# Eight cores: 64-row tiles per head, a key stack loaded through an image in memory, 512-column context pieces, and a list scheduler in place of a paced order

### What does this kernel compute?

```python
def cross(x, context, mask=None):            # three of these, 1601 keys each
    q, k, v = layernorm(x) @ Wq, ctx_norm(context) @ Wk, ctx_norm(context) @ Wv   # 16 heads of 8
    scores = einsum('bqhd,bkhd->bhqk', q, k) * hd ** -0.5
    attn = softmax(where(mask, scores, -inf) if mask is not None else scores)
    return x + einsum('bhqk,bkhd->bqhd', attn, v) @ Wo + bo

x = proto_experts(x, cond, ctx)              # L0
x = cross(gated_self(x, cond), ctx); x = mlp(x)     # L1
x = masked_cross(self_attention(x), ctx, mask); x = mlp(x)   # L2
x = cross(ada_ln(x, cond), ada_ln(ctx, cond))       # L3
```

### What does the change do?

- A head of a pair is now a tile of 64 rows: maxima and scores multiply rows 0 to 63 or 64 to 127 alone. `q_stack` holds one copy of the queries, and scores take 8 matmuls of 128 columns where there were 4 of 256. The two heads of a pair write to different banks.
- The six products of the keys are stored one by one to an image in memory, each as soon as its part is there; two loads of 48 partitions bring the stack back. The split of the keys works on pieces of 1024 columns in place of 401.
- Context steps (turns, keys, values) work on 512 columns in place of 1024.
- `plan` keeps a model of the engines' clocks, with a duration for each kind of step, and takes each time the step that can begin earliest, with ranks for ties.
- The Newton steps of all norms are on VectorE (six were on GpSimd); the mask is made at the start.

```diff
--- before.py
+++ after.py
...
 PRODUCTS = ((0, 0), (1, 0), (2, 0), (0, 1), (1, 1), (0, 2))
-PRODUCT_ROWS = (0, 8, 16, 24, 40, 48)
-MAXROW, MAXPARTS = 32, 2
+PRODUCT_ROWS = (8, 16, 24, 32, 40, 48)
+MAXROW, MAXPARTS = 0, 2
 MAXROWS = MAXPARTS * GP
...
-ON_POOL = ((3, 0), (4, 0), (6, 0), (6, 1), (7, 0), (7, 1))
+
+
+
+
+PIECE = 512
+CTX_PIECES = -(-CT * 128 // PIECE)
 PROTO_TURNS = -(-CT * T // TURN)
 
 
-
-AS_MAXIMA = {"spread": 1, "project": 3, "mlp_out": 3, "query": 2.5, "self_keys": 2.5}
-SHARE = 3.0
-
-NORM_SLOTS = 6
-
-SELF_PACE = 2
-
-WAITED_MAXIMA = 3
-
-
-def plan():
-
-    steps = []
+PE_US = {"turn": 0.11, "query": 0.24, "self_keys": 0.24, "self_values": 0.24, "stack": 0.7, "self_stack": 1.4,
+         "max": 0.1, "self_max": 0.15, "neg": 0.07, "scores": 0.25, "values": 0.45, "spread": 1.0, "o_turn": 0.11,
+         "project": 0.24, "hidden": 0.9, "mlp_out": 0.9, "ctx_turn": 0.45, "ctx_keys": 0.87, "ctx_values": 0.9,
+         "gates": 0.46, "biases": 1.4, "take": 0}
+READ_US = {"turn": 0.3, "query": 0.6, "self_keys": 0.6, "self_values": 0.34, "stack": 0.6, "self_stack": 1.6,
+           "max": 0.48, "self_max": 0.61, "neg": 1.1, "scores": 0.95, "spread": 0.5, "o_turn": 0.3, "project": 0.25,
+           "hidden": 1.2, "mlp_out": 0.25, "ctx_turn": 0.6, "ctx_keys": 1.2, "ctx_values": 0.6, "gates": 0.5,
+           "biases": 0.5, "take": 0.4}
+TILE_FORM = {"max": "rows", "self_max": "rows", "scores": "rows", "values": "columns"}
+FORM_GAP, HOP = 0.1, 0.12
+NEWTON = 3
+SPLIT_US, NEG_US, NORM_US, TABLE_US = 0.65, 0.8, 1.3, 1.3
+KEYS_US, KEY_SPLIT_US, RESCALE_US = 14.0, 12.0, 5.0
...
-            at = [("self_max", u, s, g, j) for j in range(GP)]
+            maxima += [("self_max", u, s, g, jj, par) for jj in range(GP // 2) for par in range(2)]
         else:
-            at = [("max", u, s, g, j, par, c) for j in range(GP) for c in range(CHUNKS) for par in range(2)]
-        maxima.append(((u, s, g), at + [("neg", u, s, g)]))
-    pending = []
-    done = set()
+            maxima += [("max", u, s, g, j, par, c) for j in range(GP) for c in range(CHUNKS) for par in range(2)]
+        maxima.append(("neg", u, s, g))
+        scored += [("scores", u, s, g, t) for t in range(TILES[u])]
+        summed += [*(("values", u, s, g, t) for t in range(TILES[u])), ("take", u, s, g)]
...
+    def needs(step):
+
+        kind, at = step[0], step[1:]
...
+        if kind in ("max", "self_max"):
+            keys = [("self_stack", at[0], s) for s in range(HALVES)] if kind == "self_max" else [("keys", at[0])]
+            return [("stack", *at[0:3]), *keys]
+        if kind == "scores":
+            return [("neg", *at[0:3])]
+        if kind == "values":
+            n = jobs.index(at[0:3])
+            before = [("take", *jobs[n - 1])] if n and at[3] == 0 else []
+            made = ([("self_values", at[0], s) for s in range(HALVES)] if at[0] in SELF_UNITS
+                    else [("ctx_values", at[0], CTX_PIECES - 1)]) if at[3] == 0 else []
+            return [("scores", *at), *before, *made]
...
+    def buffers(step):
+
+        if step[0] in RING_READER:
+            return ring_ends[0]
+        if step[0] == "scores":
+            n = SCORES_AT[step]
+            made = summed_at[n - 2] if n >= 2 else None
+            if made is not None and made not in ended:
+                return None
+        return turn_ends[0] if step[0] in TURN_STEPS else 0.0
...
+    def start(step):
+
+        if any(need not in ended for need in needs(step)):
+            return None
+        free = buffers(step)
+        if free is None:
+            return None
+        ready = max([free, *(ended[need] + HOP for need in needs(step))])
+        if step[0] == "neg":
+            ready = max(ready, now["dve"] + NEG_US + HOP)
+        if step[0] in ("take", "ctx_split", "ctx_ratio", "add_bias"):
+            return max(ready, now["pe"])
+        gap = FORM_GAP if form[0] != TILE_FORM.get(step[0], "whole") else 0.0
+        return max(now["pe"] + gap, ready)
 
     def emit(step):
...
+
+        steps.append(step)
+        kind, at = step[0], step[1:]
+        begin = start(step)
+        if kind in ("ctx_split", "ctx_ratio", "add_bias"):
+            us = {"ctx_split": KEY_SPLIT_US, "ctx_ratio": RESCALE_US, "add_bias": 8.0}[kind]
+            now["pool"] = max(now["pool"], begin) + us
+            ended[step] = now["pool"]
+            if kind == "ctx_split":
+                ended["keys", at[0]] = now["pool"] + KEYS_US
+            return
+        if kind == "neg":
+            now["dve"] += NEG_US
+        end = begin + PE_US[kind]
+        if kind != "take":
+            now["pe"], form[0] = end, TILE_FORM.get(kind, "whole")
+        if kind == "values":
+            ended[step] = end
...
+        now[by] = max(now[by], end + HOP) + us
+        done = now[by]
+        if kind in RING_READER:
+            ring_ends.pop(0)
+            ring_ends.append(done)
+        elif kind in TURN_STEPS:
+            turn_ends.pop(0)
+            turn_ends.append(done)
+        if kind in ("query", "self_keys"):
+            now["dve"] = max(now["dve"], done + HOP) + SPLIT_US
+            done = now["dve"]
+        if kind in ("project", "mlp_out"):
+            e = (BLOCK_OF_UNIT if kind == "project" else BLOCK_OF_MLP)[at[0]] + 1
+            if e < len(BLOCKS):
+                now["dve"] += NORM_US
+                ended["norm", e, at[1]] = now["dve"]
...
+    while any((any(chains), maxima, scored, summed, extras, bias_steps)):
+        options = []
+        for n, at in enumerate(chains):
             if at:
...
+                options.append((0, n, at))
+        if summed:
+            options.append((1, 0, summed))
+        if scored:
+            options.append((3, 0, scored))
+        if maxima:
+            options.append((1 if maxima[0][0] == "neg" else 2, 1, maxima))
+        if bias_steps:
+            options.append((4, 0, bias_steps))
+        if extras and (extras[0][1] is None or extras[0][1] in ended):
+            due = now["pe"] - last_extra[0] > EXTRA_PACE
+            options.append((-1 if due else 5, 0, extras))
+        found = []
+        for rank, n, at in options:
+            step = at[0][0] if at is extras else at[0]
+            begin = start(step)
+            if begin is not None:
+                us = PE_US.get(step[0], 0.05)
+                idle = now[readers[step[0]]] - us - HOP if step[0] in readers else 0.0
+                found.append((begin, rank, begin, begin + us, step, at))
+        found.sort(key=lambda option: option[0:2])
+        spare = [option for option in found if option[5] is extras and (option[1] < 0 or all(
+            option[3] <= other[0] + SLACK_US for other in found if other is not option))]
+        rest = [option for option in found if option[5] is not extras]
+        chosen = (spare or rest or found)[0]
+        step, at = chosen[4:6]
+        at.pop(0)
+        if at is extras:
+            last_extra[0] = chosen[2]
+        emit(step)
...
-        q_stack = sb("q_stack", [128, PAIRS, 2, T], BF16)
+        q_stack = sb("q_stack", [128, PAIRS, T], BF16)
...
-        k_scr = nc.dram_tensor("k_scratch", [3, 128, NC], BF16, kind="Internal").ap()
+        k_images = [nc.dram_tensor(f"k_image{u}", [len(PRODUCTS), 2 * HD, PAIRS, NCP], BF16, kind="Internal").ap() for u in STACK_OF]
...
 
-                sp.wait_ge(k_parts_ready, CHUNKS * (n + 1))
-                sp.dma_start(k_scr.rearrange("a p n -> p a n"), k_parts[:, :, 0:NC]).then_inc(k_stored, 16)
+                for part in range(3):
+                    if part == 0:
+                        turn_is_read(sp, last_of("ctx_keys", u))
+                    else:
+                        sp.wait_ge(k_parts_ready, 2 * n + part)
+                    for product, (_, of_key) in enumerate(PRODUCTS):
+                        if of_key == part:
+                            dst = k_images[n][product].rearrange("h a n -> a h n")
+                            sp.dma_start(dst, k_parts[:, part, :]).then_inc(k_stored, 16)
...
-                sp.wait_ge(k_stored, 16 * (n + 1))
+                sp.wait_ge(k_stored, 16 * len(PRODUCTS) * (n + 1))
                 for par in range(2):
-                    for (_, part), at in zip(PRODUCTS, PRODUCT_ROWS):
-                        p = 64 * par + at
-                        src = k_scr[part].rearrange("(a s d) n -> s d a n", s=2, d=HD)[par]
-                        sp.dma_start(stack(u)[p:p + HD, :, 0:NC], src).then_inc(k_loaded, 16)
-
-                sp.wait_ge(k_loaded, 16 * STACK_LOADS[u])
+                    p = 64 * par + PRODUCT_ROWS[0]
+                    sp.dma_start(stack(u)[p:p + HD * len(PRODUCTS)].rearrange("p a n -> p (a n)"),
+                                 k_images[n][:, par * HD:(par + 1) * HD].rearrange("m d a n -> m d (a n)")).then_inc(k_loaded[u], 16)
...
+
             def ctx_split(step):
 
-                _, u, c = step
-                at = slice(c * MXW, min((c + 1) * MXW, NC))
```

(146 more changed lines are left out.)

210 lines of the change are left out of this document (98 added, 112 removed).

### What did one profiled run look like?

The page is one execution under the profiler, slowest core; times in us unless marked ns, Lnnn a source line. Parts: engine busy times, 40 slices in busy tenths (PEclk is TensorE's granted clock), DMA queues, the critical chain, the costliest instruction groups (busy, mean ns, idle before and its releaser), DMA issues.

```text
span 557.7 us, 12291 instructions; the slowest of 8 cores (546.7 to 557.7 us)
## 1 busy us (share of the span) xinstructions
PE 444.0 (80%) x4866; PEld 288.5 (52%) x4866; DVE 321.8 (58%) x825; ACT 306.7 (55%) x428; POOL 87.4 (16%) x143
## 2 busy tenths in 40 slices
PE   0899796677678888788747768798897889888986
PEld 0557675545434545555435446455564556555554
DVE  4273356653486868631135438678885587668810
ACT  0331335555225666668525554566568766866585
POOL 5634006630000042220000000600002002200000
PEclk9999877968678999979856689899999999999999
DMA  7950000455100004450000000055500000000000
GB/s 196 321 173 0 1 0 1 122 61 71 17 0 2 2 1 121 74 109 26 1 2 0 2 1 1 10 128 68 65 2 3 1 1 2 1 2 2 7 2 6
DMA packets 7783, 22.41 MB, mean 40 GB/s; under 512 B 926, under 2 KB 3551, under 8 KB 7154
## 3 DMA queue, kind: packets, MB, share of 16 engines
q1 hardware_dynamic: 7728, 21.62, 17.8%
HBM read 17.79 MB, written 3.82 MB: 39 GB/s over the span
## 4 chain that ended last, share of the span: by engine, by line
PE 57%; DVE 12%; ACT 10%; DMA 10%; issue 6%; POOL 4%; SPq 1%; ACTq 0%
PE ob L1077 14%; PE ring L1034 12%; PE st L1056 11%; DMA k_stack<-k_scratch 6%; DVE chunk_max L1492 5%; PE st L782 5%; ACT probs L1288 3%; DMA ctx_rows<-in_ctx 2%; PE st L808 2%; PE ring L782 2%; PE st L816 1%; ACT q_stack L1281 1%; PE ob L921 1%; PE st L799 1%; PE ring L844 1%
## 5 line engine op out<-in xcount | busy, mean ns | idle before, releaser
L1492 DVE TENSOR_REDUCE chunk_max<-ring 128x1 f32<-128x401 f32 (+1 forms) x384 | 197.5, 567 | 60.9 <-PE ring L1034 55.3
L1288 ACT ACTIVATE probs<-st 128x1024 f32<-128x1024 f32 (+1 forms) x172 | 174.3, 1023 | 69.1 <-PE st L1056 67.8
L1034 PE MATMUL ring<-k_stack,q_stack 128*128 128x401 bf16 (+1 forms) x384 | 111.8, 345 | 14.3 <-DMA k_stack<-k_scratch 5.4
L1077 PE MATMUL ob<-probs,v_ones 128*16 128x128 f32 (+1 forms) x2752 | 112.9, 284 | 9.3 <-ACT probs L1288 4.4
L1056 PE MATMUL st<-q_stack,k_stack 128*128 128x256 bf16 (+1 forms) x624 | 94.9, 276 | 3.0 <-ACT q_stack L1281 1.1
L1077 PEld LDWEIGHTS ob<-probs,v_ones 128*16 128x16 f32 (+1 forms) x2752 | 62.6, 98 | 51.9 <-issue 32.3
L1056 PEld LDWEIGHTS st<-q_stack,k_stack 128*128 128x128 bf16 (+1 forms) x624 | 58.4, 99 | 29.4 <-issue 9.8
L1034 PEld LDWEIGHTS ring<-k_stack,q_stack 128*128 128x128 bf16 x384 | 29.7, 98 | 51.3 <-issue 39.4
L746 POOL TENSOR_TENSOR kf<-kf,k_parts 128x401 f32<-128x401 f32 (+1 forms) x12 | 11.4, 951 | 228.5 <-ACT k_parts L1146 228.5
L1281 ACT ACTIVATE q_stack<-ring 8x512 bf16<-8x512 bf16 x40 | 23.5, 588 | 25.1 <-PE ring L1049 24.7
L782 PE MATMUL st<-parts,const_bits 128*128 128x128 bf16 x336 | 29.6, 259 | 5.6 <-DVE parts L1519 3.4
(11 more groups left out here) (189 smaller groups left out, 518.8 us busy)
## 6 DMA issues: line engine op xcount, KB each, us to landing
k_stack<-k_scratch SPq DMA_DIRECT2D x36, 200.1 KB
k_scratch<-k_parts SPq DMA_DIRECT2D x3, 1200.8 KB, 5.3
main_weights<-in_weights_main SPq DMA_DIRECT2D x1, 2304.0 KB, 22.0
const_bits<-in_const_bits SPq DMA_DIRECT2D x1, 1536.0 KB, 26.5
k_stack<-in_weights_proto SPq DMA_DIRECT2D x1, 1408.0 KB, 17.5
k_stack<-in_weights_sequence SPq DMA_DIRECT2D x1, 1284.5 KB, 13.4
k_stack<-in_fixed_rows SPq DMA_DIRECT2D x6, 200.2 KB
ctx_rows<-in_ctx SPq DMA_DIRECT2D x1, 768.0 KB
```

What stands on the lines that cost most here:

```text
L1034: pe.matmul(free_bank(step)[:, 0:n], q_stack[:, pair, par, half(s)], stack(u)[:, pair, c * MXW:c * MXW + n], start=True, stop=True).then_i ...
L1077: ins = pe.matmul(ob[32 * j:32 * j + VW, half(par)], vx[VALUES_OF[u]][0:r, t, 2 * (GP * g + j) + par, :], probs[0:r, PROBS_AT[made] % 2, a ...
L1288: act.activation(p[0:r, :], buf[0:r, :], ACT.Exp, scale=SCALE8).then_inc(st_read, 1)
L1492: dve.tensor_reduce(chunk_max[:, j, par, c:c + 1], buf[:, 0:min(MXW, NC - c * MXW)], AX.X, ALU.max).then_inc(ring_read["dve"], 1)
```

### How fast was the old version?

| what | value |
|---|---|
| time, median of 3 (lowest to highest) | 559.4 us (556.98 to 561.36) |
| span of the profiled execution, slowest core | 557.7 us (546.7 to 557.7 over the cores) |
| PE busy, PE weight loads | 444.0 us (80%), 288.5 us |
| DVE busy | 321.8 us (58%) |
| ACT busy | 306.7 us (55%) |
| POOL busy | 87.4 us (16%) |
| mean granted TensorE clock, slowest core | 0.900 |
| chain that ended last | PE 57%, DVE 12%, ACT 10%, DMA 10%, issue 6%, POOL 4% |
| chain, largest lines | ob L1077 14%, ring L1034 12%, st L1056 11%, k_stack<-k_scratch 6% |

### What was expected?

TensorE was taken to set the pace in cross attention, with VectorE's 18.2 us a job the floor after the change. From 559.4 us, less 36, 12 and 8, plus 5 for the clock, came 508 us, range 484 to 540.

### Did it help?

Faster: a run takes 3.1% less time than it did.

| | time, median | ratio to the kernel before (95% interval) |
|---|---|---|
| before | 560.4 us | |
| after | 543.6 us | 0.9691 (0.9624 to 0.9758) |
| after, timed again in more rounds on another chip | 546.1 us (before 565.25) | 0.9662 (0.9621 to 0.9703) |

The kernel became 3.1 to 3.4% faster, some 17 to 19 us, about a third of the 51 us that were forecast, and above the range of 484 to 540 us.

A forecast was written before the change was run, and what follows sets the result against it.

The forecast's parts named there:

- A pair of heads runs side by side, a tile falls from 1.61 to 1.17 us: Cross attention on TensorE: maxima and scores cost about half, so a job takes 15.2 us in place of 20.9.
- VectorE's 18.2 us is then the floor: Cross attention: VectorE's 32 maxima of 0.568 us bound a job once TensorE falls to 15.2 us.
- 12 jobs save 3 us each, 36 us: Cross units: a job takes about 21 us in place of 24, which over 12 jobs saves 36 us.
- A less busy TensorE loses 5 us of clock: Granted clock of TensorE: less busy, it may be granted less; 5 us charged against the gain.
- The keys come sooner and give 12 us: Start of unit 1: key stack loads of 36.2 us land in half the time; 12 us counted.
- Norms and tail give 8 us: Unit boundaries and ScalarE-bound tail: these and a shorter Newton chain on VectorE give some 8 us.
- The rival of 575 us: Whole kernel: halves not side by side, lower clock, order stalls of 3 us a job; near 575 us, slower given 0.08.

### Why was the prediction right in direction and three times too large?

**The main cause of the measured 3.1 to 3.4%.** It is the new order of steps, made by the list scheduler in place of the paced plan. With the key image, the pieces and the norms alone, in the paced order and with tiles of 128 rows, the kernel took 0.9987 of before. With the list order added it took 0.9742, and with the 64-row tiles on top 0.9662 (0.9691 in the first timing). So on this path the order is worth 2.5% (14 us), the tiles 0.5 to 0.8% (3 to 5 us), the rest nothing. On the other path the order weighs more still: with 64-row tiles in the paced order the kernel took 1.0101, 1.1% more than with 128-row tiles, and the list order then gave 4.3%. Part of the order's gain is that maxima of a cross unit begin while the self unit ahead of it is still at work: forbidding that cost 1.0%. The prediction gave the order no term at all; it named it only as a risk. That the kernel came out clearly faster, as forecast, is therefore in the main luck.

**"A pair of heads runs side by side, a tile falls from 1.61 to 1.17 us": right in kind, the saving too large.** At full clock the scores took 0.22 in place of 0.44 us. But the tile of 1.61 us held three maxima, while a job has 32 maxima for 13 tiles, 2.5 on average. In the new order, with five maxima to two tiles, a tile took 1.53 us on average with 128 rows and 1.20 to 1.25 us with 64. So a tile saved about 0.3 us, not 0.44.

**"VectorE's 18.2 us is then the floor": wrong.** The forecast took 32 times the 0.568 us of one reduction. A reduction still takes 567 ns, but when several follow each other the next begins before the record of the last one ends, about 0.48 us after its start, before the change (246 of 359 starts came within 0.5 us of the last) and after it (285 of 352). The page of before shows it too: 384 reductions of 567 ns would be 218 us, and their busy time is 197.5 us. In the kernel after, 22 of them ran in 10.89 us:

```profile
485.04 10.89 DVE L1533 TENSOR_REDUCE chunk_max<-ring 128x1 f32<-128x401 f32 x22 [0.78 <-PE ring L1078]
```

The floor of a job is then 32 x 0.48 = 15.4 us, so the 0.48 us that the list scheduler books for it is the right price. The Trainium skill says that tiling speeds up TensorE but not the reading of its results (TensorEngine Tiling (Array Packing), section PSUM Bottleneck); the trace agrees, 567 ns a reduction over the whole run before and after.

**"12 jobs save 3 us each, 36 us": the step that failed, together with the 5 us charged for the clock.** The two terms forecast 31 us for the tiles, and 3 to 5 were measured. A job's maxima, from the first reduction to the last, give its length. Going from tiles of 128 rows to tiles of 64 rows with all else as after the change, six of the twelve jobs (four in each of the cross units 1, 3 and 4) became 2.2 to 2.8 us shorter (medians of the cores; the two last of unit 4 from 20.4 to 17.9 and 18.2 us). The other six changed by between 0.8 us less and 2.5 us more. The medians of whole units moved by +3.9 us in unit 1, -2.6 in unit 3 and -9.3 in unit 4. The gain per job was read from one quiet stretch, 440 to 520 us, at full clock, and spread over jobs that run beside the chain from one half of the queries to the next. There the maxima are stretched: those of the third job of unit 3 spanned 18 us, those of the fourth 34. With 128-row tiles in the same order it was 21 and 33, and in the kernel before 17 and 23, so the long fourth job comes with the new order and faster tiles do not shorten it. VectorE's records of that stretch, kernel after, show why (start us, us, instruction, idle before it):

```profile
401.61 0.28 DVE L1576 TENSOR_TENSOR x<-x,ring 128x128 f32<-128x128 f32 x1
...
404.44 0.35 DVE L1400 TENSOR_SCALAR xn<-x,mv,rstd 128x128 f32<-128x128 f32 x1
404.71 3.29 DVE L1533 TENSOR_REDUCE chunk_max<-ring 128x1 f32<-128x401 f32 x6
410.75 2.99 DVE L1533 TENSOR_REDUCE chunk_max<-ring 128x1 f32<-128x401 f32 x6 [2.76 <-PE ring L1078]
```

A residual and its norm hold the engine from 401.6 to 404.8 us, in small dependent steps, and at 410.75 a wait of 2.76 us for TensorE ends.

**"A less busy TensorE loses 5 us of clock": the direction was right, the size was not.** With tiles of 128 rows in the same order the clock was 0.91 over the span; with 64-row tiles it was 0.83. What a clock step costs can be estimated from the cores of one run, which run the same program: these two belong to the kernel after.

```profile
core 4: 541.8 us, clock 0.815
core 5: 531.3 us, clock 0.850
```

Taking the units apart over its eight cores, 0.1 of clock goes with 7.5 us in unit 1, 5.9 in unit 3 and 11.3 in unit 4 (correlations -0.76, -0.98 and -1.00). The tiles took the clock from 0.92 to 0.79, from 0.91 to 0.81 and from 0.96 to 0.91 in these units. An estimate from these numbers is 9.8 + 5.9 + 5.6 = 21 us given back, where 5 us had been charged. At equal clock the tiles would then be worth about 25 us. Two runs support it. With the score matmuls issued twice TensorE had 38 us more to do, the clock rose by 0.04 and the kernel lost 5 us only; unit 3 even became 3.6 us shorter. And in the paced order, where the clock was 0.82 with 64-row tiles and 0.91 with 128-row tiles, the 64-row tiles made the kernel 1.1% slower. The same runs set limits to it. In unit 4 the doubled scores cost 5.7 us although the clock was a little higher, so TensorE's own work sets the time there. And the time does not go with the clock in every run: with keys, pieces and norms alone the spans of the cores showed no relation (-0.02). The 21 us remain an estimate: no run held the clock fixed while it changed the tiles, and a correlation does not tell whether a low clock made a core late or its stalls lowered the clock. What exactly the clock responds to was not settled: a reordering meant to tell it left the matmuls side by side.

**"The keys come sooner and give 12 us": wrong.** The 36.2 us in the chain of waits are the length of the transfer, in which unit 0 ran. The idle time that ended on this transfer was 5.4 us on TensorE, and once the keys were early the first cross maximum waited for the queries of its own half: it came at 139.8 us in place of 142.2 (medians of the cores). The whole group of keys, pieces and norms measured 0.9987 of before, with the interval over 1.

**"Norms and tail give 8 us": not seen.** The norms are in that same group, which gave nothing; it was 9 us slower in units 3 and 4 than the kernel before, for a reason that was not tried.

In sum, the terms of the forecast were 36 (tiles), 12 (keys), 8 (norms and tail) and -5 (clock). Measured were 3 to 5 for the tiles with their clock, 0 to 1 for keys and norms, and 14 for the order. The rival of 575 us had one part right, the lower clock, and two wrong: the halves did run side by side, and the new order gained. Its sum needs the 8 us of norms and tail as well as the keys; with the keys alone it gives 583 us.

### What carries over to other kernels?

A saving on TensorE may lower the clock that it is granted: with scores and maxima halved it fell from 0.91 to 0.83, and by an estimate this took back most of the saving. A term for it can be estimated from how the spans of single cores go with their clock, where they do. When the duration of one instruction is multiplied by a count, look first at how far apart the starts are (0.48 us for a record of 0.567 us here), and when one tile is taken as the pace, count what it holds. For a transfer in the chain, take the idle time that ended on it (5.4 us), not its length (36.2 us), and ask what the waiting engine needs next. In a kernel of dependent halves, what a faster tile gives must be summed over each job by the wait that ends last there; the order of the steps was worth at least three times the faster tiles here.

### What did the runs show of the hardware that was not expected?

- Added work on TensorE can shorten a stage: with the score matmuls issued twice, the median time from the first maximum of unit 3 to that of unit 4 was 100.9 us against 104.5, at a clock of 0.93 against 0.81. In unit 4, at 0.94 against 0.91, it lengthened the stage, 113.9 us against 108.2.
- Equal busy shares hide unequal clocks: the slowest core's TensorE was busy 80% of the span before and after, at 0.90 and 0.82.
- Four 64-row matmuls written one after another for the same rows, then four for the other rows, took 0.24 us, against 0.22 us when the rows alternate. In the trace their starts still come in close pairs, 8 to 21 ns apart, a pair every 55 ns or so.
- Reductions of 401 columns are recorded with 567 ns each, but in a row they begin 0.48 us apart, so 22 of them took 10.89 us.
- In three later runs on one chip the clock records of four cores also hold one stretch of 15.1 us at 0.8125, from about 25 us after the start, where those of the kernel after hold 0.5 and 1.0 only.
